# A block of modulation, state-space scan and expert network on eight cores: an earlier scan start, unread products in TensorE's waits, and polynomial sums made ahead

## The edit

- Lead-in: the units of the exponentials stand as 1, 3, 1 in slots -11, -2, -1 (before 2, 2, 1, 1, 2 in slots -11, -10, -3, -2, -1), and slots 0, 3 and 12 take one more each. W_in has a semaphore of its own, and VectorE, not ScalarE, makes both of its halves.
- Products whose result nobody reads (`keep_clock`, before only 16 of them in slot 5 of a chunk's back half, from chunk 1 on) go into more places: 12 small ones at the start, 10 before the first projection, 26 in slot -11, 12, 8 and 14 in slots 5, 6 and 11, and 16, 8 and 16 in slots 18, 20 and 21.
- The 32 products of the second modulation part stand between the units of slot 0 (before, after the network's place in slot 1).
- Of each exponential's polynomial two sums, B (read by the last sum) and C (read by the transposed factor), are made as soon as their inputs exist, in slots -8 and 0 to 3, where before both were made with the third unit's sums. One of the five instructions stays at that place and joins C to the third term; the number of instructions is the same. B is kept in four tiles that are idle then.
- GpSimd makes the low half of the input of chunk 1 to 3 (`h1l`) before its sum of step 3, not behind it.
- The logits wait for the whole of `xn`, and the network's first product only for its first half.

```diff
...
@@ -202,7 +202,7 @@
             if c == 0:
-                MISC += [(s0 + 17, LATE, "mod", c, s_row_col, 1), (s0 + 20, LATE, "mod_t", c, s_row_t, 1)]
+                MISC += [(s0 + 16, LATE, "mod", c, s_row_col, 1), (s0 + 20, LATE, "mod_t", c, s_row_t, 1)]
             s0 = NS * c
@@ -230,8 +230,12 @@
-        def xdiag(i, slot):
-            return scratch[4 * i + slot].rearrange("p (b c) -> p b c", c=P)[:, 0:KD * KD:KD + 1, :]
+        def diagonal(t):
+            return t.rearrange("p k c -> p (k c)").rearrange("p (b c) -> p b c", c=P)[:, 0:KD * KD:KD + 1, :]
+        def ones_done(name):
+            order = [p for slot in sorted(POLYS) for p in POLYS[slot]]
+            return 2 * order.index(name) + 2
         ident_k = ident[:].unsqueeze(1).to_broadcast([P, KD, P])
@@ -247,6 +251,8 @@
         NR = len(ROUNDS)
+        WITH_ONE = [xb[:, :, :], res[:, :, :], y[:, 1, :, :], dtx[:, 1, :, :]]
+        POLYS = {-8: ["B0"], 0: ["B1", "C0"], 1: ["B2", "C1"], 2: ["B3", "C2"], 3: ["C3"]}
@@ -255,8 +261,8 @@
         left = list(UNITS)
-        for slot, count in [(-11, 2), (-10, 2), (-3, 1), (-2, 1), (-1, 2)] \
-                + [(slot, 3 if slot % 3 else 2) for slot in range(NS + 2)]:
+        for slot, count in [(-11, 1), (-2, 3), (-1, 1)] \
+                + [(slot, 3 if slot % 3 or slot in (0, 3, 12) else 2) for slot in range(NS + 2)]:
             FILL[slot], left = FILL.get(slot, []) + left[:count], left[count:]
@@ -378,7 +384,7 @@
                 ld(s_ld_mod, wmod_sb[:, :, 0:2 * D], a["L0_wmod"][:, 0:2 * D].rearrange("(k p) n -> p k n", p=P))
-                ld(s_ld_in, win_sb.rearrange("p (k c) -> p k c", k=KD), a["L0_attn_W_in"].rearrange("(k p) n -> p k n", p=P))
+                ld(s_ld_win, win_sb.rearrange("p (k c) -> p k c", k=KD), a["L0_attn_W_in"].rearrange("(k p) n -> p k n", p=P))
                 ld(s_ld_in, b_in[:], colk(a["L0_attn_b_in"]))
...
@@ -547,6 +553,10 @@
                     rstd(mv_b, rs_b, s_b_stat, 12 * b + 4 * (n - 1), s_b_rstd, 6 * b + 2 * (n - 2))
+                if n == 3 and f is not None and f > 0:
+                    g.wait_ge(s_h1, 2 * f + 2)
+                    wait(g, s_g_pe, f - 1)
+                    G.tensor_tensor(h1l[:, f % 2, :, :], th[:], h1h[:, f % 2, :, :], ALU.subtract).then_inc(s_h1l, 1)
                 if sc is not None and slot < STEPS - 1:
@@ -555,10 +565,6 @@
                     G.tensor_tensor(y[:, sc % 2, :, :], y[:, sc % 2, :, :], product(i), ALU.add).then_inc(s_y, 1)
-                if n == 3 and f is not None and f > 0:
-                    g.wait_ge(s_h1, 2 * f + 2)
-                    wait(g, s_g_pe, f - 1)
-                    G.tensor_tensor(h1l[:, f % 2, :, :], th[:], h1h[:, f % 2, :, :], ALU.subtract).then_inc(s_h1l, 1)
                 for pj in pieces_at(slot):
@@ -598,7 +604,7 @@
                 if rd == 4:
-                    pe.wait_ge(s_ex_q, NROT + 5 * i + 3)
+                    pe.wait_ge(s_ex_f, i + 1)
                 if kind == "T":
@@ -641,6 +647,9 @@
                     pe.wait_ge(s_mod_a, 2)
+                if use == "j" and c == 0:
+                    pe.wait_ge(s_win_hi, 1)
+                    keep_clock(u_bank, 10)
                 if use == "t":
@@ -672,11 +681,6 @@
                     pe.wait_ge(s_ld_mod2, N_LD_MOD2)
-                    for j in range(8):
-                        for k in range(KD):
-                            last = M(misc[:, j:j + 1], wmod2_sb[:, k, j * P:(j + 1) * P], cTs[:, k, :],
-                                     start=(k == 0), stop=(k == KD - 1))
-                    last.then_inc(s_row_pe, 1)
                 elif use == "mod_t":
@@ -704,6 +708,7 @@
                 elif use == "logits":
+                    pe.wait_ge(s_xn, 4 * c + 4)
                     for t in range(NT):
@@ -733,6 +738,14 @@
+            def mod_part(u):
+                for j in range(3 * u, min(3 * u + 3, 8)):
+                    for k in range(KD):
+                        last = M(misc[:, j:j + 1], wmod2_sb[:, k, j * P:(j + 1) * P], cTs[:, k, :],
+                                 start=(k == 0), stop=(k == KD - 1))
+                if u == 2:
+                    last.then_inc(s_row_pe, 1)
@@ -742,7 +755,7 @@
                 if p == 0:
-                    pe.wait_ge(s_xn, 4 * m + 4)
+                    pe.wait_ge(s_xn, 4 * m + 2)
                     pe.wait_ge(s_v_ev, 2 * NROT)
@@ -794,18 +807,39 @@
-            def keep_clock():
-                for _ in range(16):
-                    M(hp[0][:, 0:CH], w1h[:, 0, 0:P], w1h[:, 1, 0:CH], start=True, stop=True)
+            def keep_clock(bank, count):
+                for _ in range(count):
+                    M(bank[:, 0:CH], w_inh[:, 0, 0:P], w_inh[:, 1, 0:CH], start=True, stop=True)
+            IDLE_MISC = {5: (12, s_row_t, 1), 6: (8, s_row_t, 1), 11: (14, s_bcf, 2)}
+            def keep_clock_in(slot, n, b):
+                if slot in IDLE_MISC:
+                    count, s, value = IDLE_MISC[slot]
+                    pe.wait_ge(s, value)
+                    keep_clock(misc, count)
+                if slot in (NS + 2, NS + 4):
+                    pe.wait_ge(*round_taken(NR - 1, 0))
+                    keep_clock(hp[0], 16 if slot == NS + 2 else 8)
+                if n == 5 and b is not None:
+                    if b == 0:
+                        pe.wait_ge(*round_taken(NR - 1, 0))
+                    keep_clock(hp[0], 16)
             def fill(slot):
-                for rd, i in units_at(slot):
+                if slot == -11:
+                    keep_clock(u_bank, 26)
+                for u, (rd, i) in enumerate(units_at(slot)):
                     exp_unit(rd, i)
+                    if slot == 0:
+                        mod_part(u)
                 for j in chain_at(slot):
...
             pe.wait_ge(s_const, 3)
+            for _ in range(12):
+                M(u_bank[:, 0:P], ident[:], ident[:], start=True, stop=True)
             pe.wait_ge(s_mod_v, 2)
@@ -827,8 +861,7 @@
                 smalls(slot, LATE)
-                if n == 5 and b is not None and b > 0:
-                    keep_clock()
+                keep_clock_in(slot, n, b)
                 fill(slot)
@@ -851,9 +884,6 @@
             A(mod_col[:], misc[:, 0:4], ACT.Copy).then_inc(s_mod_a, 1)
-            act.wait_ge(s_ld_in, N_LD_IN)
-            A(w_inh[:].rearrange("p k c -> p (k c)"), win_sb, ACT.Copy, scale=WS).then_inc(s_win_hi, 1)
-            A(b_gh[:], b_in[:, 2:4], ACT.Copy, scale=0.5).then_inc(s_par_a, 1)
             act.wait_ge(s_par_v, 2)
@@ -877,6 +907,8 @@
                 if slot == -13:
+                    act.wait_ge(s_ld_in, N_LD_IN)
+                    A(b_gh[:], b_in[:, 2:4], ACT.Copy, scale=0.5).then_inc(s_par_a, 1)
                     act.wait_ge(s_ld_attn, N_LD_ATTN)
@@ -1087,6 +1119,11 @@
             V_.tensor_scalar(mod_col[:, 2:4], mod_col[:, 2:4], 1.0, None, ALU.add).then_inc(s_par_v, 1)
+            w_in = [t[:].rearrange("p k c -> p (k c)") for t in (w_inh, w_inl)]
+            v.wait_ge(s_ld_win, 16)
+            V_.tensor_scalar(w_in[0], win_sb, WS, None, ALU.mult).then_inc(s_win_hi, 1)
+            v.wait_ge(s_win_hi, 1)
+            V_.scalar_tensor_tensor(w_in[1], win_sb, WS, w_in[0], ALU.mult, ALU.subtract).then_inc(s_win_lo, 1)
@@ -1095,21 +1132,26 @@
-            nq = [0]
-            def q_inc(inst):
-                inst.then_inc(s_ex_q, 1)
-                nq[0] += 1
+            def poly(name):
+                kind, i = name[0], int(name[1])
+                a_1, a_2, w_1 = xm(i, 0), xm(i, 2), WITH_ONE[i]
+                if kind == "B":
+                    v.wait_ge(*round_taken(0, i))
+                    dst, c_2, c_one = w_1, Y2 / SC, 1.0 / SC
+                else:
+                    v.wait_ge(s_ex_q, i + 1)
+                    v.wait_ge(s_ex_one, ones_done(name) - 2)
+                    dst, c_2, c_one = a_1, (X6 - X7 * X3) / (X5 * SC), X4 / (X5 * SC)
+                V_.scalar_tensor_tensor(dst, a_2, c_2, a_1, ALU.mult, ALU.add).then_inc(s_ex_one, 1)
+                v.wait_ge(s_ex_one, ones_done(name) - 1)
+                V_.scalar_tensor_tensor(diagonal(dst), ident_k, c_one, diagonal(dst), ALU.mult, ALU.add).then_inc(s_ex_one, 1)
...
-                    v.wait_ge(s_win_hi, 1)
-                    V_.scalar_tensor_tensor(w_inl[:].rearrange("p k c -> p (k c)"), win_sb, WS,
-                                            w_inh[:].rearrange("p k c -> p (k c)"), ALU.mult, ALU.subtract).then_inc(s_win_lo, 1)
                 if slot == 7:
@@ -1118,7 +1160,7 @@
                         v.wait_ge(*round_taken(0, i))
-                        q_inc(V_.scalar_tensor_tensor(xm(i, 1), xm(i, 2), X2 / (X1 * SC), xm(i, 0), ALU.mult, ALU.add))
+                        V_.scalar_tensor_tensor(xm(i, 1), xm(i, 2), X2 / (X1 * SC), xm(i, 0), ALU.mult, ALU.add).then_inc(s_ex_q, 1)
                     if rd == 2:
@@ -1126,20 +1168,14 @@
```

(22 more changed lines are left out.)

## The program it belongs to

```python
mod = (_silu(L0_c) @ L0_wmod).reshape(L0_c.shape[0], 6, 1, -1)     # six rows of shifts, scales, gates
h = _layernorm(x, axis=-1) * (1 + ca) + sa
# _L0_attn_ref: proj = h @ W_in + b_in, in two halves x_ssm and x_gate
x_conv = jax.nn.silu(_causal_depthwise_conv(x_ssm, conv_w, conv_b))
BC = x_conv @ W_bc + b_bc
dt = jax.nn.softplus(x_conv @ W_dt + b_dt)
def step(h, inp):                                # scanned over the tokens, 16 states a feature
    dA = jnp.exp(dtt[:, :, None] * A)
    h = h * dA + (dtt * xt)[:, :, None] * Bt[:, None, :]
    y = jnp.einsum('bdn,bn->bd', h, Ct) + xt * D
y = y * jax.nn.silu(x_gate);  out = y @ W_out + b_out        # + h, layernorm, times ga, added to x
...
# _L0_ffn_ref, on the normed and modulated result
abel = gelu(xn @ aw1 + ab1) @ aw2 + ab2
nonabel = _rotate(_moe(xn, gate_w, gate_b, ew1, eb1, ew2, eb2), gens)   # 6 experts, top 2
def _rotate(x, gens):
    for i in range(NROT):                        # NROT = 4, gens[i] is 256 x 256
        x = x @ expm(gens[i])
    return x
gate = jax.nn.sigmoid(jnp.concatenate([abel, nonabel], axis=-1) @ gc_w + gc_b)
mixed = abel * (1.0 - gate) + nonabel * gate
```

## Where the time went without the edit

| | |
|---|---|
| time, median of 3 | 441.61 us (441.6 to 443.41) |
| profiled execution, its own time | 443.74 us, with a span of 441.9 us |
| span and mean granted TensorE clock, cores 0, 1, 4, 5 | 441.9, 439.4, 440.3, 441.9 us; 0.897, 0.897, 0.891, 0.894 |
| the same, cores 2, 3, 6, 7 | 425.3, 427.3, 423.4, 426.3 us; 0.959, 0.955, 0.970, 0.963 |
| busy, slowest core (5) | TensorE 89%, VectorE 71%, ScalarE 56%, GpSimd 40% |
| granted clock in 40 slices of 11 us, tenths | 9999869798987767888888888999899999999999 |

### Profiler output for the unedited kernel

How to read it: one execution, slowest core, us unless ns; L and a number is a source line. 1 busy time by engine, 2 the same in 40 slices (tenths; PEclk the granted TensorE clock), 3 DMA queues, 4 the chain that set the end, 5 groups by cost and what they waited for, 6 DMA issues and landing times. The chain is left out here.

```text
span 441.9 us, 6613 instructions; the slowest of 8 cores (423.4 to 441.9 us)
## 1 busy us (share of the span) xinstructions
PE 393.0 (89%) x2233; PEld 325.5 (74%) x2233; DVE 312.5 (71%) x596; ACT 249.1 (56%) x563; POOL 178.6 (40%) x182
## 2 busy tenths in 40 slices
PE   3779937987996779999999999998999999999994
PEld 3558736775875567778888887886787888888883
DVE  2428999857788879479798949999799947203014
ACT  1458335988974864974478477656356350462511
POOL 2002244796794643336545424663243613003000
PEclk9999869798987767888888888999899999999999
DMA  7776503543210000000000000000000000000000
GB/s 153 197 223 59 161 1 85 159 128 122 92 37 0 0 2 0 1 1 1 1 1 1 1 1 26 0 1 0 2 1 1 26 0 1 0 1 24 1 0 27
DMA packets 21998, 17.01 MB, mean 39 GB/s; under 512 B 9662, under 2 KB 19020, under 8 KB 21964
## 3 DMA queue, kind: packets, MB, share of 16 engines
q1 hardware_dynamic: 21692, 16.58, 14.4%
q10 hardware_dynamic: 272, 0.00, 0.0%
HBM read 15.53 MB, written 1.05 MB: 38 GB/s over the span
## 5 line engine op out<-in xcount | busy, mean ns | idle before, releaser
L557 POOL TENSOR_TENSOR y<-y,ring 128x512 f32<-128x512 f32 x63 | 81.6, 1296 | 92.4 <-DVE ring L1351 91.8
L782 PE MATMUL ep<-we,hid 128*128 128x256 f32 x384 | 93.6, 401 | 0.8 <-DVE na L1246 0.8
L1005 ACT ACTIVATE hid<-hp,b 128x256 f32<-128x256 f32 x128 | 53.8, 471 | 71.3 <-PE hp L759 71.3
L759 PE MATMUL hp<-xn,w1h 128*128 128x256 f16 x512 | 89.2, 288 | 3.0 <-issue 2.7
L782 PEld LDWEIGHTS ep<-we,hid 128*128 128x128 f32 x384 | 75.8, 202 | 12.7 <-DVE na L1246 1.3
L1345 DVE TENSOR_TENSOR_SCAN ring<-ring,state,u_bank 128x256 f32<-128x256 f32 x96 | 68.2, 735 | 4.6 <-issue 0.2
L759 PEld LDWEIGHTS hp<-xn,w1h 128*128 128x128 f16 x512 | 52.2, 104 | 13.8 <-issue 4.2
L903 ACT ACTIVATE ring<-dts,neg_a 128x256 f32<-128x256 f32 x128 | 54.9, 497 | 2.3 <-POOL dts L547 0.8
L759 PE MATMUL hp<-xn,w1l 128*128 128x256 f16 x256 | 52.2, 288 | 0.0
L1339 DVE TENSOR_TENSOR u_bank<-dtx,bc_bank 128x512 f32<-128x512 f32 x64 | 44.0, 688 | 11.1 <-PE bc_bank L635 11.0
L1351 DVE TENSOR_TENSOR ring<-ring,bc_bank 128x512 f32<-128x512 f32 x64 | 43.9, 686 | 2.2
(11 more groups left out here) (235 smaller groups left out, 613.7 us busy)
## 6 DMA issues: line engine op xcount, KB each, us to landing
stg<-in_L_ffn_ew_dram SPq DMA_DIRECT2D x6, 512.0 KB, 4.2
we<-in_L_ffn_ew_dram SPq DMA_DIRECT2D x6, 512.0 KB, 6.2
xr<-in_L_attn_x_dram SPq DMA_DIRECT2D x4, 256.0 KB, 11.0
we<-in_L_wmod_dram SPq DMA_DIRECT2D x1, 1024.0 KB, 12.2
stg<-in_L_ffn_aw_dram SPq DMA_DIRECT2D x2, 512.0 KB, 10.7
wa<-in_L_ffn_aw_dram SPq DMA_DIRECT2D x2, 512.0 KB, 11.5
out_dram<-nr SPq DMA_DIRECT2D x3, 256.0 KB, 2.1
ring<-in_L_wmod_dram SPq DMA_DIRECT2D x1, 512.0 KB, 5.7
```

The lines of the kernel that those rows point to most:

```text
L557: G.tensor_tensor(y[:, sc % 2, :, :], y[:, sc % 2, :, :], product(i), ALU.add).then_inc(s_y, 1)
L759: last = M(o, wpart[:, k, ms], xpart[:, k, :], start=(i == 0), stop=(i == 5))
L782: last = M(bank, hidden_t[:, (j0 + kk // ME) % 4, kk % ME, t * P:(t + 1) * P], w[:, w0 + kk, :], start=(kk == 0), stop=(kk == nk - 1))
L1005: last = A(hidden_t[:, j % 4, 2 * half + tile, :], src, ACT.Gelu, bias=b1[:, h:h + 1], scale=1.0 / WS)
```

## Forecast, written ahead of the run

Scan steps between VectorE and TensorE were to set the pace until about 165 us, then TensorE. Terms -4.3 - 4 + 1 - 2.5 + 1 = -8.8 gave 432.8 us, with clock gains in slots 18 to 21 431.5; range 423 to 438.

## Timing with the edit

Slower: a run takes 0.71% more time than it did.

The changed kernel took 445.69 us (median of 22 executions) against 442.01 us (22 executions) before: ratio 1.0071, 95% interval 1.0038 to 1.0103, so 0.7% slower. The medians are of all 22 executions, the ratio and its interval of the fast ones alone, in which no die was slower than the other. The profiled execution of it took 441.29 us, the lowest of the 22, and its span is 439.4 us. So the result needs two answers: what the change does to a core, and what makes the slowest of eight.

A forecast was written before the change was run, and what follows sets the result against it.

The forecast's parts named there:

- what I could not size: Granted clock of 0.81 on the four slowest cores over the busy middle; if it goes, they come near 425 us.
- My strongest case against: Added products hold 0.81 to the end, costing 29 us over the 125 us after 275 us: 461 us; slower 0.04.
- 4.3 us less: Lead-in: dt products start behind one exponential unit, not four, at 27.10 us with input ready at 22.75; about 4.3 us gained.
- TensorE is free: Slot 3: GpSimd's low half before its sum of step 3 ends TensorE's 7.30 us wait; 4 us of it counted.
- my two terms: 4 us gained from slot 3's wait; 1 us against it for modulation products and the extra unit in slot 0.
- the -8.8 us of my terms: Sum over lead-in, slot 3, slot 0 and unread products: -4.3 - 4 + 1 - 2.5 + 1, giving 432.8 us.
- A microsecond won early reaches the end almost whole: From about 165 us TensorE is busy without a gap, so time won before then was taken to shorten the end.
- 2 to 3 us, and 1 us against it: Unread products hold the clock where it was 0.55: 2 to 3 us gained, 1 us lost to products outlasting their wait.

The follow-up runs named there:

- the two later comparisons: The changed kernel, no edit, run again beside the kernel before in two other jobs: 441.49 against 444.53 us and 441.43 against 443.85 us.

## Looking back

### Why the prediction was wrong

I forecast 431.5 us, 10 us faster. Measured were 445.69 against 442.01 us, 0.7% slower (interval 1.0038 to 1.0103). Two things lie between.

**The main cause of the measured outcome.** The time is that of the slowest of eight cores, and that is nearly always a core of a pair that spends about 160 us at a granted clock of 0.81. I call such a pair of neighbouring cores held and the others free; a mean clock under 0.925 shows it. Held cores ended at 439.9 us on average before, free ones at 427.2 (35 executions). In the two later comparisons, in which each core of both kernels was counted, the change gained 1.3 and 2.2 us on held cores (to 438.6 and 438.2 us) and 3.3 and 4.1 us on free ones (to 423.8 and 423.1 us). Against so small a gain the state of the held cores decides the sign.

In the first comparison, which came out slower, the changed kernel's held cores were slower than in the later ones. The kernel before was not the odd one there: its 442.01 us lies in the 441.2 to 444.5 us of its four other medians, while 445.69 us stands against 441.49 and 441.43 us. Of its 17 executions below 452 us 15 had all four pairs held and the other two three, and 52 of these 132 held cores had a mean clock of 0.902 or less and took 442.2 us on average, the other 80 took 437.7 us; the slowest of eight came to 443.4 us. In the later comparisons 2.2 and 1.6 pairs were held, only 4 of 48 held cores had so low a clock, the slowest of eight came to 439.3 and 439.5 us, and the changed kernel was faster by the medians: 441.49 against 444.53 us and 441.43 against 443.85 us. The number of held pairs by itself moves little: in these later ones the slowest of eight was 439.0 us on average with one pair held and 439.8 us in the one execution with four. So the 0.7% is not a property of the order of the instructions alone; it came with a lower clock on the changed kernel's held cores in that comparison. Why the clock was lower and nearly all pairs were held there is open: only its fastest execution was traced, the cores of the kernel before were not counted in it, and the variants (unread products in the lead-in alone, 1.7 pairs held; none at all, 1.8; in the slots alone, 2.6; with zeros in them, 2.6) gave no clear pattern.

**Step by step.**

- The clock. I named 0.81 as what I could not size, took it for a property of four cores and thought of it as there or not. In the traces it is one stretch of 159 to 163 us for a pair, once in an execution. Before it lay over the network's part (from 116 us on), and the scan steps 24 to 63 took 185.3 us instead of 171.9. In the changed kernel it starts at 21 to 33 us, and where it began at 21 to 25 us the same steps took 173.3 us, but steps 9 to 24 took 81.5 us instead of 73.2. So moving the stretch did not save it: the spans of held and of free cores differ by 13 to 15 us in both kernels. My strongest case against was that the added products hold 0.81 to the end, for 461 us. In the profiled execution it did not come, the stretch ended at 181 to 184 us with TensorE fully busy. But in three of the 22 timed executions of the changed kernel the four cores of a die had a mean clock of 0.80 to 0.83 and the time was 471 to 475 us. None of these has a trace, so whether the added products did it is open.
- The lead-in: "4.3 us less". The dt products start at once after their input, as I said, and step 0 comes 3.3 us earlier (37.6 to 34.3 us on free cores). Right in kind, too large in size: 4.3 us was the wait of one core, and the free cores had waited 3.5 us on average; also the input itself came 1.0 us later in the changed kernel (22.9 to 24.0 us). On held cores it is 1.7 us (37.5 to 35.8 us): where 0.81 began at 21 to 25 us, the way from the dt products to step 0 took 12.0 to 13.3 us, on free cores 10.2.
- The wait of 7.3 us of TensorE in slot 3 for GpSimd's low half: with the order turned, "TensorE is free", and "4 us" of it counted. This step failed. With GpSimd's order turned alone, TensorE still waited 5.64 us, behind a weight piece on GpSimd, and from step 3 to step 4 it took 14.49 us, as before (14.48). VectorE was busy 13.55 of 14 us there, with fifteen polynomial sums in a row before the step's product. I had said that it is almost fully busy there (9.72 of 10 us) and priced TensorE's wait all the same. What goes with the shorter distance in the changed kernel, 7.2 us on free cores and 8.2 us on held ones, is the polynomial work taken out of slot 3; this was not tried alone. It stands mostly in slots 0 to 2 now, and step 1 to 2 grew from 5.5 to 8.4 us. Steps 0 to 4 gained 2.3 us in all, about the 3 us of my two terms (4 us, less 1 us for slot 0), so that the size fits is luck.
- What I left out, and it cost most: the slots behind. Steps 4 to 9 took 6.5 us more on free cores (20.1 to 26.6 us), with and without the unread products. About half is in steps 4 to 6, where VectorE now has more sums of the exponentials ahead of its step product. The other half is in steps 7 to 9: TensorE's exponential rounds wait for ScalarE, which stands behind the tanh of chunk 1's convolution (4.4 us in slot 6 alone, on a core without the unread products), and the spreads of B and C stand behind these rounds. The chain from the projection to this tanh is 16 us long in both kernels. Steps 9 to 24 gave 2.7 us back. The sum on free cores: -3.3 - 2.3 + 6.5 - 2.7, and 0.2 in the rest, is -1.6 us in the profiled executions, against the -8.8 us of my terms. "A microsecond won early reaches the end almost whole" was the assumption behind all terms, and it failed between steps 4 and 9. From step 24 to 63 the two kernels take the same time (171.9 and 172.2 us).
- The unread products: "2 to 3 us, and 1 us against it". With those in the slots alone added to a kernel without any, the time at 1.2 GHz fell by 9.3 us on free cores (27.3 to 18.0 us), and the span by 0.8 us: most of that slow time was not on the path. On held cores the span rose by 1.8 us, from 437.9 to 439.7 us, in one execution each.

That the clock went to 0.81 agrees with what the Trainium skill says in TensorE: Matmul & The Clock Gate, under "Seeing it yourself": a peak-current limit takes the clock to 13/16, which is 0.8125. By that text it takes a whole die, once three cores of it are at work, lasts as long as the load, and spares zeroed inputs. The traces differ, and they decide: pairs were held one by one, in three traces one alone of four; the stretch ended after about 160 us with TensorE fully busy. With zeros in the unread products (the rest computed on real data) 2.6 pairs were held against 2.2; a run on zeros throughout was not made. The three untraced executions of 471 to 475 us look like that text: the four cores of one die at a mean of 0.80 to 0.83.

### What to carry to other kernels

A long wait of one engine is worth its length only if no other engine is busy through it: look at the busy time of all engines in the window between two beats of the pipeline before pricing it, and then at what stands in order behind, where the wait may come back. Where the metric is the slowest of several cores and the clock of some of them drops, compare like cores of both kernels (held with held, free with free) before believing a per cent; a gain of 1 to 2 us cannot be seen through a difference of 13 us that comes and goes with the execution.

### What was not expected of the hardware

- In the traces the stretch at 0.81 comes by pairs of neighbouring cores, starts within 0.5 us on both, lasted 158.6 to 163.3 us wherever it began, and came to a pair once per profiled execution or not at all. Where it begins goes with the kernel in the main: at 116 to 119 us before (with GpSimd's order turned at 99 to 100 us on two pairs and 36 us on one), at 71 to 74 us in two kernels without unread products in the lead-in and 32 us in a third, at 21 to 33 us in all traces with them.
- What it costs was not the same wherever it lay. In the kernels with the reordering held cores ended behind the free ones of the same trace by 11.7 us with the stretch from 22 us on, by 14.1 to 14.6 us from 32 or 33 us on, and by 13.6 and 16.2 us from 71 or 72 us on. In the kernel before it was 15.3 us from 116 us on, but with GpSimd's order turned 10.0 us from 100 and 6.0 us from 36 us on, and with the unread products of the lead-in 7.4 us from 24 us on.
- The clock fell to 1.2 GHz for 7 to 10 us in the lead-in of the changed kernel although 12 small products had run ahead of it (on the slowest core 0.54 on average from 8 to 18 us, with TensorE busy for 7.45 of these 10 us).
